# Storing expert results at once, loading slices a burst earlier, and a planner that knows the DMA-issuing queue

## What was changed

The store of a slice's result is put in the queue right behind the copy that makes the result; before, one result stayed back, and the last was stored after a pause. A slice's load (XL) is a step of its own (fetch), put behind the transposition of a slice that stands two slices earlier in the work, instead of with the weights. The last result of a part of the work is carried into the next part, often the next round. The planner's model gets SP as a fifth engine, with a time for issuing (SP_US) and one for landing (LANDS). The planner's constants and wished positions are set anew.

```diff
--- before.py
+++ after.py
@@ -149,12 +149,18 @@
 
 ACT_US = {"XS": 0.27, "EH": (1.3, 0.5), "EY": 0.27, "SC": 0.495, "SS": 0.495, "WS": 0.29, "XT": 0.29, "OPT": 0.29, "EF": (0.72, 0.5), "EBT": 0.27, "WV": 0.29}
 
+
+SP_US = {"KD": 8.6, "XL": 1.1, "EL": (1.1, 0.55), "YS": 0.5, "LX": 0.5, "CL": 0.5, "ML": 0.5, "ST": 0.5, "KP": 0.5,
+         "XB": 0.5, "ZF": 0.5}
+LANDS = {"KD": 2.5, "XL": 2.5, "EL": 3.5, "YS": 2.5, "LX": 4.0, "CL": 6.0, "ML": 6.0, "ST": 2.0, "KP": 2.0, "XB": 2.5,
+         "ZF": 3.0}
+
 POOL_US = {"LN2": 3.1, "RM2": 1.5, "RS": 0.75, "SCT": 4.4, "GA": 4.4}
 
 FILL = {"QP": 0.87, "KC": 0.68, "VC": 0.74, "SV": 0.5, "MS": 0.32, "NS": 0.22, "NC": 0.22, "MC": 0.1, "OT": 0.45,
         "OPM": 0.43, "RT": 0.1, "EBM": 0.43, "ES": 0.9, "SC": (0.09, 0.3), "SS": 0.32, "WS": 0.87, "XT": 0.22, "OPT": 0.22,
-        "EF": 0.87, "EBT": 0.2, "WV": 0.43, "LX": 3.0, "CL": 8.0, "KD": 10.0, "ML": 8.0, "EL": 4.0, "ST": 3.0, "RK": 0.35,
-        "XS": 0.15, "EH": 0.93, "EY": 0.93, "XL": 4.0, "YS": 3.0, "KP": 3.0, "XB": 3.0, "ZF": 4.0}
+        "EF": 0.87, "EBT": 0.2, "WV": 0.43, "LX": 3.0, "CL": 8.0, "KD": 10.0, "ML": 8.0, "EL": 9.0, "ST": 3.0, "RK": 0.35,
+        "XS": 0.15, "EH": 0.93, "EY": 0.93, "XL": 9.0, "YS": 7.0, "KP": 3.0, "XB": 3.0, "ZF": 4.0}
 
 SHAPES = {"SC": ("RR", "FR"), "MC": "RR", "MS": "FR", "SS": "FR", "WV": "CC", "WS": "CC"}
 
@@ -169,7 +175,7 @@
              "OT": ("sct",), "EY": ("ys",)}
 
 
-LENGTH = (127.0, 134.6)
+LENGTH = (124.5058, 138.5608)
 
 
 class Model:
@@ -177,6 +183,7 @@
 
     def __init__(self, other=None):
         self.pe, self.dve, self.act, self.pool = (other.pe, other.dve, other.act, other.pool) if other else (0, 0, 0, 0)
+        self.sp = other.sp if other else 0
         self.banks = list(other.banks) if other else [0] * BANKS
         self.table, self.shape = (other.table, other.shape) if other else (ACT.Exp, "F")
         self.splits = list(other.splits) if other else [0] * 4
@@ -298,14 +305,18 @@
             self.dve = max(self.dve, first) + self.cost(DVE_US, x)
             self.ready[id(x)] = self.dve + IN_PE + (0.9 if x.kind in ("LN1", "RM1") else 0)
             return idle
+        if x.kind in SP_US:
+            self.sp = max(self.sp, first) + self.cost(SP_US, x)
+            self.ready[id(x)] = self.sp + LANDS[x.kind]
+            return 0
         self.ready[id(x)] = max(self.pe, first) + self.cost(FILL, x)
         return 0
 
 
 
 
-NEAR, AHEAD, SOON, MOST, SLACK = 0.0571, 179.0, 0.32, 3, 2
-HEAVY, DRY = 0.091, 0.0000
+NEAR, AHEAD, SOON, MOST, SLACK = 0.04360, 70.710, 0.2928, 3, 2
+HEAVY, DRY = 0.10014, 0.00000
 
 
 def weave(plan, length, *lists):
@@ -400,6 +411,7 @@
         self.waiting, self.groups, self.follow, self.pulled = [], [], [], 0
 
         self.unit, self.units, self.turn, self.turns, self.loaded, self.stores = {}, 0, {}, 0, set(), []
+        self.unfinished = None
         self.model = Model()
 
     def make(self, kind, needs="", **more):
@@ -683,21 +695,27 @@
         self.loaded.add((item, part))
         kind, q, i, l = item
         slot = self.unit[item] % EXPERT_SLOTS
-        out = []
-        if kind == "slice" and part == 0:
-            turn = self.turn[item] = self.turns % 2
-            self.turns += 1
-            out.append(self.put(("slice", q, i), "XL", l=l, g=q, i=i, slot=turn))
-            out[-1].of.update(table=self.at["table", q], sct=self.at["sorted", q], turned=self.at.get(("turned", turn)))
-            if q == i == 0:
-                out[-1].of.update({("zeroed", n): self.at["zeroed", n] for n in range(4)})
+        out = self.fetch(item)
         step = self.put(("load", part, item), "EL", l=l, g=q, i=i, j=part, slot=slot, role=kind)
         step.of["free"] = self.at.get(("free", part, slot))
         if kind == "slice":
             step.of["row"] = self.at["slice", q, i]
         return out + [step]
 
-    def turned(self, item):
+    def fetch(self, item):
+
+        kind, q, i, l = item
+        if kind != "slice" or item in self.turn:
+            return []
+        turn = self.turn[item] = self.turns % 2
+        self.turns += 1
+        step = self.put(("slice", q, i), "XL", l=l, g=q, i=i, slot=turn)
+        step.of.update(table=self.at["table", q], sct=self.at["sorted", q], turned=self.at.get(("turned", turn)))
+        if q == i == 0:
+            step.of.update({("zeroed", n): self.at["zeroed", n] for n in range(4)})
+        return [step]
+
+    def turned(self, item, known):
 
         kind, q, i, l = item
         if kind != "slice":
@@ -705,7 +723,8 @@
         slot = self.turn[item]
         step = self.at["turned", slot] = self.put(("turned", item), "XS", l=l, slot=slot)
         step.of.update(xl=self.at["slice", q, i], used=self.at.get(("used", slot)))
-        return [step]
+        later = [other for other in known[known.index(item) + 1:] if other[0] == "slice"]
+        return [step] + (self.fetch(later[1]) if len(later) > 1 else [])
 
     def hidden(self, item, p):
 
@@ -752,10 +771,10 @@
         self.at["free", 1, unit] = self.at["made", unit] = step
         return out
 
-    def store_sums(self, most):
+    def store_sums(self):
 
         out = []
-        while len(self.stores) > most:
+        while self.stores:
             item, step, slot = self.stores.pop(0)
             kind, q, i, l = item
             out.append(self.put(("ys", slot), "YS", g=q, i=i, slot=slot))
@@ -767,15 +786,16 @@
 
     def experts(self, t, items, coming):
 
-        p, out, behind = t % 2, [], None
+        p, out, behind = t % 2, [], self.unfinished
         known = items + coming
-        for item in known[:2]:
+        for item in known[:1] if behind else known[:2]:
             out += self.load(item, 0) + self.load(item, 1)
+        out += self.load(known[1], 0) if behind and len(known) > 1 else []
         k = 0
         while k < len(items):
             burst = items[k:k + 2] if items[k][3] == 0 else items[k:k + 1]
             for item in burst:
-                out += self.turned(item)
+                out += self.turned(item, known)
             piece = []
             for item in burst:
                 piece += self.hidden(item, p)
@@ -783,17 +803,20 @@
                 if behind:
                     piece += self.result(behind, p)
                     piece += self.load(known[k + 1], 1) if k + 1 < len(known) else []
-                    piece += self.store_sums(1)
+                    piece += self.store_sums()
                 behind = item
                 k += 1
             if items[k - 1][3] == 0:
                 out.append(piece)
             else:
                 out += piece
-        out += self.result(behind, p)
-        if len(known) > k + 1:
-            out += self.load(known[k + 1], 1)
-        return out + self.pause(1.0) + self.store_sums(0)
+        self.unfinished = behind if coming and behind[0] == "slice" else None
+        if self.unfinished is None:
+            out += self.result(behind, p)
+            if len(known) > k + 1:
+                out += self.load(known[k + 1], 1)
+            out += self.store_sums()
+        return out
 
     def combine(self, n):
 
@@ -846,29 +869,30 @@
     return order
 
 
-WHEN = [{"route": (0.084, 0.484), "keys": (0.177, 0.43), "values": (0.233, 1), "self": (0.014, 0.607),
-         "load": (0.319, 1), "context": (0.97, 0.98)},
-        {"route": (0.042, 0.451), "keys": (0.552, 0.562), "values": (0.119, 0.34), "self": (0.029, 0.629),
-         "load": (0.54, 0.666), "context": (0.527, 0.705), "cross masks": (0.355, 0.604),
-         "self masks": (0.796, 0.806)}]
-
-
...
+WHEN = [{"route": (0.1, 0.5), "keys": (0.177, 0.3858), "values": (0.198, 0.975), "self": (0.0088, 0.58),
+         "load": (0.4838, 1), "context": (0.95, 1)},
+        {"route": (0.1168, 0.4889), "keys": (0.3768, 0.3974), "values": (0.119, 0.4057), "self": (0.029, 0.629),
+         "load": (0.5578, 0.6418), "context": (0.5159, 0.7983), "cross masks": (0.3205, 0.6333),
+         "self masks": (0.786, 0.796)}]
+
+
...
```

More of the change, by code:

```diff
@@ L846, in numbered @@
     return order
-WHEN = [{"route": (0.084, 0.484), "keys": (0.177, 0.43), "values": (0.233, 1), "self": (0.014, 0.607),
-         "load": (0.319, 1), "context": (0.97, 0.98)},
-        {"route": (0.042, 0.451), "keys": (0.552, 0.562), "values": (0.119, 0.34), "self": (0.029, 0.629),
-         "load": (0.54, 0.666), "context": (0.527, 0.705), "cross masks": (0.355, 0.604),
-         "self masks": (0.796, 0.806)}]
-WORKED = [[(4, 4, 0.553, 1), (5, 6, 0, 1), (6, 6, 0, 1), (7, 6, 0, 1), (8, 1, 0, 0.2)],
[7 rows of a table removed]
-COMBINED = {0: (8, 0.443, 0.718), 1: (9, 0.419, 0.729), 2: (10, 0.443, 0.718), 3: (11, 0.443, 0.718),
[6 rows of a table removed]
+WHEN = [{"route": (0.1, 0.5), "keys": (0.177, 0.3858), "values": (0.198, 0.975), "self": (0.0088, 0.58),
[3 more added lines that the diff above has]
+         "self masks": (0.786, 0.796)}]
+WORKED = [[(4, 4, 0.55, 1), (5, 6, 0, 1), (6, 6, 0, 1), (7, 6, 0, 1), (8, 1, 0, 0.3134)],
```

(1 more changed line is left out.)

## The computation

```python
def _moe(x, rw, rb, w1, b1, w2, b2):
    router_weights = jax.nn.softmax(xf @ rw + rb, axis=-1)
    topw, topi = jax.lax.top_k(router_weights, K)
    topw = jax.nn.softmax(topw, axis=-1)
    combine = jnp.zeros((T, E), xf.dtype).at[jnp.arange(T)[:, None], topi].add(topw)
    h = jax.nn.gelu(jnp.einsum('td,edf->etf', xf, w1) + b1[:, None, :], approximate=False)
    eo = jnp.einsum('etf,efd->etd', h, w2) + b2[:, None, :]
    out = jnp.einsum('etd,te->td', eo, combine)
    return out.reshape(x.shape)
# layer 0 (layer 1 alike, with rmsnorm, silu and a shared expert)
x = _layernorm(x + _attn(x, x, x, ..., True), ln1_g, ln1_b)
x = _layernorm(x + _attn(x, encoder_output, encoder_output, ..., False), ln2_g, ln2_b)
x = _layernorm(x + _moe(x, router_w, router_b, e_w1, e_b1, e_w2, e_b2), ln3_g, ln3_b)
```

## Baseline

| | before |
|---|---|
| time, median of 3 runs (lowest to highest) | 5075.48 us (5052.24 to 5086.06) |
| the profiled execution: its time, its span | 5063.58 us, 5062.2 us |
| PE busy | 4271.4 us (84%) |
| DVE busy | 3444.8 us (68%) |
| ACT busy | 2562.7 us (51%) |
| POOL busy | 931.5 us (18%) |
| PE's granted clock over the span, as a share of full speed | 0.893 |
| first slice loaded, first dense or shared expert of layer 1 on PE | at 631.0 us, at 2812.5 us |
| idle time of PE in all (span less busy) | 790.8 us |

### Profiler output for the unedited kernel

How to read it: one execution, slowest core, us unless ns; L and a number is a source line. 1 busy time by engine, 2 the same in 40 slices (tenths; PEclk the granted TensorE clock), 3 DMA queues, 4 the chain that set the end, 5 groups by cost and what they waited for, 6 DMA issues and landing times. The chain is left out here.

```text
span 5062.2 us, 102884 instructions
## 1 busy us (share of the span) xinstructions
PE 4271.4 (84%) x38328; PEld 2445.3 (48%) x38694; DVE 3444.8 (68%) x9566; ACT 2562.7 (51%) x5547; POOL 931.5 (18%) x1093
## 2 busy tenths in 40 slices
PE   6999988777777787878778888899998988898996
PEld 3455444444444444444434444455554554555565
DVE  6887865665646556665566766777777877777773
ACT  2555555545554455554445555554454544455553
POOL 2111111111212122121111121211221211121201
PEclk8998887888888878987788999999999999999998
DMA  3332122212221122222322233223333323333333
GB/s 109 77 80 77 33 64 52 47 39 48 56 64 40 45 48 63 56 43 64 73 61 74 70 93 81 72 79 87 89 92 84 82 76 85 89 99 94 78 103 103
DMA packets 243710, 363.22 MB, mean 72 GB/s; under 512 B 47848, under 2 KB 159232, under 8 KB 243216
## 3 DMA queue, kind: packets, MB, share of 16 engines
q1 hardware_dynamic: 235200, 340.87, 27.5%
q0 software_dynamic: 7680, 15.74, 1.0%
q10 hardware_dynamic: 336, 0.01, 0.0%
HBM read 227.35 MB, written 50.33 MB: 55 GB/s over the span
## 5 line engine op out<-in xcount | busy, mean ns | idle before, releaser
L1568 ACT ACTIVATE probs_c<-b 128x512 f32<-128x512 f32 (+1 forms) x3584 | 1737.7, 573 | 950.3 <-PE b L1168 947.7
L1335 DVE CUSTOM_DVE_ANT_0 b<-b,mcross_q 128x512 f32<-128x512 f32 (+1 forms) x2048 | 1121.3, 604 | 355.3 <-PE b L1056 351.5
L1329 DVE TENSOR_REDUCE chunk_max<-b 128x1 f32<-128x512 f32 x1536 | 974.6, 683 | 534.1 <-PE b L1056 529.7
L1186 PE MATMUL sums<-probs_c,vc 128*32 128x256 f32 x13312 | 994.6, 417 | 2.1 <-ACT probs_c L1568 2.0
L1056 PE MATMUL b<-kc,qc 32*128 32x512 f32 (+1 forms) x4096 | 860.1, 431 | 121.6 <-ACT slice_sum L1597 30.4
L1056 PEld LDWEIGHTS b<-kc,qc 32*128 32x128 f32 x4096 | 431.9, 197 | 375.0 <-DVE chunk_max L1329 99.5
L1168 PE MATMUL b<-qc,kc 32*128 32x256 f32 (+1 forms) x6656 | 563.1, 355 | 28.5 <-DVE k_lo L1388 5.6
L1186 PEld LDWEIGHTS sums<-probs_c,vc 128*32 128x32 f32 x13312 | 359.1, 115 | 380.4 <-issue 181.6
L1168 PEld LDWEIGHTS b<-qc,kc 32*128 32x128 f32 (+1 forms) x6656 | 335.8, 196 | 337.2 <-issue 204.0
L1158 PE MATMUL b<-mcross_k,ident_b 128*128 128x512 bf16 (+1 forms) x1589 | 429.6, 378 | 72.0 <-DVE chunk_max L1335 24.1
L1563 ACT ACTIVATE probs_s<-b 128x512 f32<-128x512 f32 x512 | 277.3, 594 | 282.2 <-PE b L1120 279.4
(11 more groups left out here) (220 smaller groups left out, 5197.5 us busy)
## 6 DMA issues: line engine op xcount, KB each, us to landing
w_in<-in_experts SPq DMA_DIRECT2D x208, 256.0 KB, 2.8
w_back<-in_experts SPq DMA_DIRECT2D x208, 256.0 KB
kc<-k_hi SPq DMA_DIRECT2D x1024, 50.0 KB
ctxT<-in_ctxT SPq DMA_DIRECT2D x32, 800.5 KB, 5.4
kc<-k_lo SPq DMA_DIRECT2D x512, 50.0 KB
mask_words<-in_mcross SPq DMA_DIRECT2D x32, 800.5 KB
mask_words<-in_mcrossT SPq DMA_DIRECT2D x32, 768.0 KB
slice<-sorted_rows SPq DMA_DIRECT2D x176, 64.0 KB, 1.8
```

The lines of the kernel that those rows point to most:

```text
L1186: last = pe.matmul(acc[HP * j:HP * j + HP, :], T["vc"][x.p][0:x.kn, v0:v0 + HP], probs_of(T, x)[0:x.kn, j, half:half + S], start=x.j == 0, ...
L1329: done = dve.tensor_reduce(best[:, x.i:x.i + 1], tile, AX, ALU.max)
L1335: done = dve.tensor_tensor_reduce(part, part, mask, 1.0, -3e38, ALU.add, ALU.max, best[:, qt:qt + 1])
L1568: act.activation(probs_of(T, x)[0:x.kn, x.j, 0:n], tile[0:x.kn, 0:n], ACT.Exp, scale=SCALE).then_inc(M["a_read"], 1)
```

## Measured

Change in run time: -13.3%.

The changed kernel takes 4402.22 us, the median of 10 runs (4382.53 to 4426.05), against 5079.28 us (5052.24 to 5099.01, 10 runs): a ratio of 0.8671, 95% interval 0.8648 to 0.8694, or 677 us less. The profiled execution of the changed kernel was the longest of all that were taken, 4439.51 us at a granted clock of 0.950, where the one of 4401.20 us had 0.960. The two profiles therefore differ by 624 us, and what follows accounts for those.

The account below looks back on a forecast made before the run. TensorE was taken to pace the kernel, kept waiting in layer 0's expert work by SyncE's queue. 5075 - 250 (slice and weight waits) - 40 (banks freed earlier) + 70 (remaining waits, new positions) = 4855 us, range 4730 to 5000 us.

Parts of the forecast that it names:

- waits of slices and weights: TensorE's waits for slices and second weight matrices, 335 us in sum; about three quarters, 250 us, were expected to go.
- banks freed earlier: Result copies waiting 288.6 us for stores keep banks from later matmuls; freeing them earlier was to give perhaps 40 us.
- loss of 70 us: Allowance added back for VectorE waits standing behind the removed ones and for the new positions in layer 1.
- a dozen key transfers: In SyncE's queue, small transfers were said to come late because they stand behind these; one weight wait was 11.22 us.
- the waits of stores: Result copies wait 288.6 us for the store freeing their buffer; banks freed earlier were priced at perhaps 40 us.
- layer 1 has little to gain: Layer 1, with TensorE busy 455 of 500 us, was given no gain, only part of the 70 us loss.
- the clock was named: Fuller TensorE stretches should raise the granted clock, 0.83 in layer 0's expert work; no separate gain was set.

## Afterwards

### Why the prediction had the direction and missed the size

The forecast was 4855 us, with a range of 4730 to 5000 us; 4402 us was measured, three times the gain that was forecast.

**What set the time.** The main cause of the gain is that TensorE no longer stands still for transfers that SyncE's queue issues too late. Its idle time fell from 790.8 to 300.5 us, and gaps of over 3 us from 51 with 438.5 us to 4 with 21.2 us. The larger part comes from the new order of expert work. With that order alone and the planner and its constants put back, the kernel took 4637.91 us, 441 us less than before, most of it in layer 0, whose expert rounds fell from 1807.5 to 1450.9 us. Letting the planner know the queue gave another 168 us on top (4469.80 us) and the retuned constants 68 us. These shares depend on the order in which the parts are added: the planner's knowledge alone gave 193 us, and as the last part it gave 101 us. Of the 624 us between the two profiles 490 us are idle time and 134 us are busy time, the same matmuls at a higher granted clock.

**The sum against the runs.** The forecast took off 250 us for waits of slices and weights and 40 us for banks freed earlier, 290 us in all, where the new order alone gave 441 us. It then added 70 us for waits behind the removed ones and for the new positions, where the planner's knowledge and the new constants took off another 236 us. The larger miss, 306 of 457 us, is therefore that loss of 70 us, and the second and third step below are what it left out.

**Each step of the new order removes one kind of wait, as the prediction said.** Fetching slices earlier alone took the waits for slices from 249.8 to 32.3 us and the time to 4881.16 us, by 205 us. Storing at once in addition took away the waits of result copies for stores (288.6 us of ScalarE's time before, 180.9 us with the early fetch alone) and 128 us. Carrying the last result into the next part in addition took the waits for the second weights from 96.7 to 1.6 us and gave 103 to 116 us. Fetch and carried result thus gave 308 to 321 us: the prediction had priced them at three quarters of 335 us of waits, and nearly all of it went. With the planner's old model put back in the final kernel, the time was 4503.11 us, 101 us more, and still 576 us below the kernel before.

**Key moves stand ahead of the late loads, and are not all of the wait.** The prediction said that slices, second weights and stores come late because they stand behind a dozen key transfers. In the trace before, at least six key transfers were issued in the 12 us ahead of 26 of the 33 loads of slices that TensorE waited for, and of 80 of the 143 others; for second weights it is all ten that it waited for, and 61 of the 198 others. But the queue and the load hold more than that. Of the 249.8 us in which TensorE waited for slices, SyncE was issuing key transfers for 106 us. For 58 us it was reading the slice's two table entries (the row and the expert) into its registers, which stands right ahead of each such load and took a median of 1.45 us up to the issue. For 66 us the load was issued and on its way. An early fetch hides all three. How much shorter key moves alone would have given was not tested.

**First step that failed: the waits of stores were priced at 40 us.** The prediction took the copies that wait for a store as a side matter. With the early fetch in place, the store at once was worth 128 us. TensorE's rows blamed on that copy summed to only 36 us before, to 56 us with the early fetch alone, and to 147 us with the planner's knowledge alone: as other waits go, these come out. The 56 us that went with the store at once are not all of the 128 us; where the rest came from was not traced to single waits.

**Second step that failed: "layer 1 has little to gain".** It was read as 91% busy and given nothing but a possible loss, and it gave 271 us: 52 us with the new order alone, 133 us when the planner also knew the queue, 86 us with the new constants. Its idle time fell from 274.6 to 91.9 us and its busy time from 2064.5 to 1976.2 us. In twelve of its fifteen rounds TensorE stood still for 7 to 12 us at a stretch. In four of the twelve, the earliest, it waited for a slice or a second weight matrix. In seven the profile puts the gap down to VectorE, and in all seven VectorE had itself just waited 9.2 to 12.3 us for mask words; in the round that was looked at closely, the mask load stood behind two key moves, 17.2 us of issuing. With the new order alone VectorE still waited 149.5 us for masks in layer 1 (118.8 us before), with the planner's knowledge in addition 1.8 us, and these rounds fell from 2286.6 to 2154.0 us. New constants and positions on top of the new order, without the planner's knowledge, do it as well (33.8 us of mask waits, 2119.0 us), so the two overlap.

**Third step that failed: the clock was named and not priced.** The prediction said that fuller stretches should raise the clock and then set its gain, with the room lost to other waits, at a net loss of 70 us. Busy time fell by 134 us for the same matmuls: in layer 0's expert rounds from 1420.7 to 1357.2 us with the clock from 0.83 to 0.92, in layer 1 from 2064.5 to 1976.2 us with the clock from 0.93 to 1.00 of full speed, the upper of its two levels, 2.4 GHz. What TensorE did around it: it was idle for 21% of the first stretch and 12% of the second before the change, and for 7% and 4% after it. The clock records show the lower level, 1.2 GHz, for 609 and 307 us of the two stretches before, and for 246 and 14 us after.

**What the room was lost to.** The loss of 70 us for waits behind the removed ones and for worse positions did not come in layer 1, where it was expected. VectorE was busy 1090.9 us of layer 0's 1807.5, and after the change 1095.3 of 1456.9, so it does not bind there yet. Two losses show between the profiles of the kernel with new order, new planner and old constants and the final one: the first five rounds take 701.3 and 720.5 us, at a granted clock of 0.90 and 0.88 and with about the same idle time (86.0 and 92.3 us), and the expert rounds of layer 0 take 1427.2 and 1456.9 us. Whether the new constants cause them stays open: the final kernel's profile is its longest execution, and runs of that one kernel spread over 57 us with the clock.

The Trainium skill has in DMA: Bandwidth & Descriptors, section Issuing engines are not separate DMA queues, that issuing from several engines only saves the sequencer's issuing time, "which is usually small relative to the DMA itself". For the load of a slice this case's trace agrees: a median of 0.34 us of issuing against 1.8 us from issue to landing. It says nothing of what stands behind many issues in a row: two key moves kept the queue for 17.2 us ahead of the mask load, and VectorE waited 10.20 us for it. How long a key transfer itself takes, no trace here shows.

### What to carry to other kernels

When one engine issues all transfers in order, ask of each late wait what stood ahead of it in that queue, and follow waits credited to another engine one step further: the engine named here was itself waiting for a transfer. Count everything that stands in the queue, also what is read into registers ahead of a load. Order loads a whole unit of work ahead of their use and stores right behind what makes them, before teaching a planner to work around the queue. Price a stretch by the gaps in it and by the clock that it is granted, not by its busy share: two stretches of 79% and 88% busy gave 19% and 12% of their length.

### What the runs showed of the hardware

Removing idle gaps gave time twice. In the two large stretches the same matmuls took 4.5% and 4.3% less busy time once the idle time was gone (64 of 1421 us, 88 of 2064 us), with the granted clock up by 0.09 and 0.07. The Trainium skill says in Perfetto Trace Analysis, section Matmul Optimizations, that the matmul engine scales its power with its utilization, so that matmuls should run back to back in batches. The two large stretches agree. The second round shows that more than the share decides: with the same number of matmuls, TensorE was busy 93% of it before and after, at a granted clock of 0.94 and then 0.83, and the round took 118.2 and 129.3 us. The clock records show the lower of the two levels, 1.2 GHz, for 13.7 us of it before and for 44.4 us after. What lowered the clock there stays open.

```profile
203.30:321.50 118.20, 109.51 (x1044) 59.30 (x1045) 98.04 (x213) 67.55 (x145) 25.90 (x29) 0.94 0.31 81
```

```profile
209.10:338.40 129.30, 120.86 (x1044) 64.72 (x1041) 97.59 (x212) 67.59 (x146) 26.53 (x31) 0.83 0.31 82
```

The executions of one kernel differ in the same way: those of the changed kernel run from 4382.53 us at a granted clock of 0.968 to 4439.51 us at 0.950.

SyncE's queue also holds its other work. In the kernel before, 24 key transfers kept it for 17.2 us, a median of 0.63 us each, and reading two table entries ahead of the load of a slice kept it for a median of 1.45 us more.
